# A graph-attention block whose probability transposes move to the next step

**Profiler page.** One profiled execution on the slowest core, in us unless ns is written; L12 is line 12 of the kernel. 1 busy time (PEld: TensorE's weight loads), 2 busy tenths in 40 slices (PEclk: granted clock), 3 DMA queues, 4 the chain that ended last, 5 costly groups with the idle time before them and its releaser, 6 DMA issues.

```text
span 1139.4 us, 24203 instructions
## 1 busy us (share of the span) xinstructions
PE 1056.9 (93%) x8460; PEld 826.8 (73%) x8460; DVE 625.1 (55%) x1228; ACT 724.1 (64%) x2631; POOL 386.5 (34%) x391
## 2 busy tenths in 40 slices
PE   6889999989999899998999989999899999999877
PEld 4677777767777677776777767777677777778655
DVE  6645655645655546555456545565465565554443
ACT  4557766747666477665676656676566766677664
POOL 1224324424334244232343332442323433443332
PEclk9999999999999899998999989999899999999998
DMA  6101111110111101111111111011111111011111
GB/s 223 47 28 39 57 45 44 54 58 29 56 44 41 58 29 56 57 38 49 38 47 57 48 39 57 29 56 57 30 57 38 47 57 57 29 38 39 38 38 38
DMA packets 30459, 56.54 MB, mean 50 GB/s; under 512 B 3456, under 2 KB 3584, under 8 KB 30336
## 3 DMA queue, kind: packets, MB, share of 16 engines
q1 hardware_dynamic: 30336, 54.87, 14.4%
HBM read 38.08 MB, written 16.78 MB: 48 GB/s over the span
## 4 chain that ended last, share of the span: by engine, by line
issue 57%; POOL 20%; PE 15%; DVE 6%; DMA 1%; ACT 1%; POOLq 1%
POOL probs L267 14%; POOL residual L261 5%; PE ps_vo L549 5%; PE ps_qk L549 3%; DVE probs L442 3%; PE ps_quad L633 2%; PE ps_quad L625 2%; PE ps_yt L646 1%; DMA x_in<-in_x 1%; DVE neg_max L447 1%; POOL rstd L254 1%; DVE stats L389 1%; PE ps_ht L657 0%; POOLq L265 0%; DVE inv_sum L452 0%
## 5 line engine op out<-in xcount | busy, mean ns | idle before, releaser
L267 POOL TENSOR_TENSOR probs<-probs,inv_sum 128x512 f32<-128x512 f32 x256 | 272.1, 1081 | 661.8 <-DVE inv_sum L452 661.8
L309 ACT ACTIVATE probs<-probs,neg_max 128x128 f32<-128x128 f32 x1024 | 396.8, 393 | 148.1 <-DVE neg_max L447 148.1
L442 DVE SCALAR_TENSOR_TENSOR probs<-ps_quad,mask_bias 128x512 f32<-128x512 f32 x256 | 174.2, 681 | 112.4 <-PE ps_quad L625 101.9
L549 PE MATMUL ps_qk<-ht_hi,wqkv_hi 128*128 128x512 f32 x496 | 217.3, 438 | 1.5 <-DVE ht_lo L413 1.5
L413 DVE SCALAR_TENSOR_TENSOR ht_lo<-ps_ht,ht_hi 128x512 fp32r<-128x512 f32 x61 | 42.2, 692 | 296.6 <-ACT ht_hi L342 296.6
L336 ACT ACTIVATE pt<-ps_quad 128x512 f32<-128x512 f32 x256 | 144.1, 591 | 95.6 <-PE ps_quad L633 95.6
L633 PE MATMUL ps_quad<-identity,probs 128*128 128x128 f32 x1024 | 162.6, 282 | 42.9 <-POOL probs L267 37.3
L633 PEld LDWEIGHTS ps_quad<-identity,probs 128*128 128x128 f32 x1024 | 119.8, 142 | 111.4 <-POOL probs L267 92.9
L549 PE MATMUL ps_qk<-ht_lo,wqkv_hi 128*128 128x512 f32 x496 | 199.6, 402 | 0.0
L549 PE MATMUL ps_qk<-ht_hi,wqkv_lo 128*128 128x512 f32 x496 | 198.8, 401 | 0.0
L309 ACT ACTIVATION_READ_ACCUMULATOR probs<-probs,neg_max 128x1 f32 x1024 | 196.5, 192 | 0.0
(11 more groups left out here) (74 smaller groups left out, 1198.2 us busy)
## 6 DMA issues: line engine op xcount, KB each, us to landing
residual<-in_x SPq DMA_DIRECT2D x66, 256.0 KB, 2.6
out<-residual SPq DMA_DIRECT2D x64, 256.0 KB, 2.7
x_in<-in_x SPq DMA_DIRECT2D x62, 256.0 KB, 2.8
probs<-in_w_qkv SPq DMA_DIRECT2D x1, 1024.0 KB, 6.6
pt<-in_w_qkv SPq DMA_DIRECT2D x1, 1024.0 KB, 8.9
qt<-in_w_qkv SPq DMA_DIRECT2D x1, 1024.0 KB, 9.8
kt<-in_w_proj SPq DMA_DIRECT2D x1, 1024.0 KB, 12.0
out_bias<-in_b_proj SPq DMA_DIRECT2D x1, 256.0 KB, 7.6
```

Source lines behind the costliest of these rows:

```text
L267: nc.gpsimd.tensor_tensor(by_head(probs[:, j, :]), by_head(probs[:, j, :]), inv_sum[:, heads].unsqueeze(2).to_broadcast([P, CHUNKS, N]), A ...
L309: last = nc.scalar.activation(tile, tile, ACT.Exp, bias=neg_max[:, at:at + 1], scale=-1.0, accum_out=row_sum[:, at:at + 1])
L442: nc.vector.scalar_tensor_tensor(out=by_head(probs[:, j, :]), in0=by_head(ps_quad[j][:, :]), scalar=-SCALE, in1=mask_bias[:, :].unsqueeze( ...
L549: done = nc.tensor.matmul(out_tile, s(k), m(k), start=(first and k == ks[0] and n == 0), stop=(last and k == ks[-1] and n == 2))
```

**Starting point.**

| | us |
|---|---|
| Median of 3 runs | 1142.89 (1141.44 to 1143.6) |
| The profiled execution | 1141.17, span 1139.4 |
| TensorE matmuls busy | 1056.9 (93% of the span) |
| TensorE weight loads busy | 826.8 (73%) |
| ScalarE busy | 724.1 (64%) |
| VectorE busy | 625.1 (55%) |
| GpSimd busy | 386.5 (34%) |

**Computes.**

```python
h = jnp.maximum(_layernorm(x, axis=-1), 0.0)          # x: (64, 128, 512)
qkv = (h @ Wqkv + bqkv).reshape(b, n, 3, 16, 32)      # Wqkv: (512, 1536)
q, k, v = jnp.transpose(qkv, (2, 0, 3, 1, 4))
mask = adj + jnp.eye(n) > 0                           # adj: (128, 128)
scores = jnp.einsum('bhnd,bhmd->bhnm', q, k) * 32 ** -0.5
scores = jnp.where(mask, scores, finfo.min)
attn = jax.nn.softmax(scores, axis=-1)
y = jnp.einsum('bhnm,bhmd->bhnd', attn, v)            # heads put back together
out = x + y @ Wproj + bproj
```

**Patch.** The attention of a batch is spread over three steps. Step a does scores, mask and softmax of batch a; step a+1 does its four probability transposes in one run, the copies of them to pt, and P.V at the end; step a+2 splits y into its halves, runs the output projection and adds the residual. TensorE's order in a step becomes scores(a), K, projection(a-2), transposes(a-1), V(a), row transposes, Q, P.V(a-1). The probabilities and the softmax statistics get two slots. A transpose run now also waits until the scores of the current batch have been read from the same bank, and the scores no longer wait for the copies of the transposes of the batch just before but for those of two batches before. On VectorE the residual add moves behind the masks; on ScalarE the four copies of the transposes move between the third and the fourth exponential quad, and the copy of the rows moves ahead of that of Q. After the last step one more round of transposes, P.V and projection runs. The diff is cut where only a slot index is added.

```diff
@@ -79,10 +83,10 @@
         kt = sb("kt", [P, 2, CHUNKS, GROUP * N])
         v = sb("v", [P, 2, E])
 
-        probs = sb("probs", [P, QUADS, CHUNKS * N])
-        neg_max = sb("neg_max", [P, HEADS])
-        row_sum = sb("row_sum", [P, HEADS])
-        inv_sum = sb("inv_sum", [P, HEADS])
+        probs = sb("probs", [P, 2, QUADS, CHUNKS * N])
+        neg_max = sb("neg_max", [P, 2, HEADS])
+        row_sum = sb("row_sum", [P, 2, HEADS])
+        inv_sum = sb("inv_sum", [P, 2, HEADS])
         pt = sb("pt", [P, QUADS, CHUNKS * N])
         yt_hi = sb("yt_hi", [P, CHUNKS, N], F32R)
         yt_lo = sb("yt_lo", [P, CHUNKS, N], F32R)
...
@@ -279,13 +283,13 @@
                 if attention:
                     if not opening:
                         bias_previous(i, t)
-                    normalise_probs(a, 0)
+                    normalise_probs(a, 0, t % 2)
+                    normalise_probs(a, 1, t % 2)
                 if front:
                     inverse_std(4 * i + t, t % 2)
                 if attention:
-                    normalise_probs(a, 1)
-                    normalise_probs(a, 2)
-                    normalise_probs(a, 3)
+                    normalise_probs(a, 2, t % 2)
+                    normalise_probs(a, 3, t % 2)
 
             def attention_step(i, t, par):
                 step(i, t, par, False, False, True, False)
...
@@ -350,26 +354,25 @@
 
             def step(i, t, par, front, middle, attention, opening):
                 m, a = 4 * (i - 1) + t, 4 * (i - 2) + t
+                started = a if isinstance(a, int) else BATCHES
                 if attention:
-                    if not opening:
-                        yt_high(a - 1)
-                    exp_quad(a, 0)
+                    if started >= 2:
+                        yt_high(a - 2)
+                    exp_quad(a, 0, t % 2)
                 if middle:
                     keep_k(m, i, t, par)
                 if attention:
-                    exp_quad(a, 1)
-                    exp_quad(a, 2)
+                    exp_quad(a, 1, t % 2)
+                    exp_quad(a, 2, t % 2)
+                    if started >= 1:
+                        for j in range(QUADS):
+                            pt_quad(a - 1, j)
+                    exp_quad(a, 3, t % 2)
                     keep_v(a, t % 2)
-                    exp_quad(a, 3)
-                    pt_quad(a, 0)
-                    pt_quad(a, 1)
+                if front:
+                    ht_high(i, t, par)
                 if middle:
                     keep_q(m, i, t, par, attention)
-                if attention:
-                    pt_quad(a, 2)
-                    pt_quad(a, 3)
-                if front:
-                    ht_high(i, t, par)
                 if isinstance(i, int):
                     for piece in {(0, 1): (K_FIRST,), (0, 3): (Q_FIRST, K_REST, Q_REST),
                                   (1, 0): (V_ALL,), (1, 1): (PROJ_ALL,)}.get((i, t), ()):
...
@@ -379,6 +382,9 @@
                 step(i, t, par, False, False, True, False)
 
             pipeline(act, step, attention_step)
+            yt_high(BATCHES - 2)
+            for j in range(QUADS):
+                pt_quad(BATCHES - 1, j)
             yt_high(BATCHES - 1)
 
         @block.vector
...
@@ -436,20 +442,20 @@
                 nc.vector.tensor_scalar(mask_bias[:, :], mask_bias[:, :], 1.0, -MASKED, ALU.subtract, ALU.mult).then_inc(mask_step, 1)
                 dve.wait_ge(mask_step, 3)
 
-            def masked_max(a, j):
+            def masked_max(a, j, slot):
                 dve.wait_ge(scores_in_psum, 4 * a + j + 1)
-                wait(dve, pt_in_psum, 4 * a + j - 3)
-                nc.vector.scalar_tensor_tensor(out=by_head(probs[:, j, :]), in0=by_head(ps_quad[j][:, :]), scalar=-SCALE,
+                wait(dve, pt_in_psum, 4 * a + j - 7)
+                nc.vector.scalar_tensor_tensor(out=by_head(probs[:, slot, j, :]), in0=by_head(ps_quad[j][:, :]), scalar=-SCALE,
                                                in1=mask_bias[:, :].unsqueeze(1).to_broadcast([P, CHUNKS, N]),
                                                op0=ALU.mult, op1=ALU.add).then_inc(scores_masked, 1)
                 heads = slice(CHUNKS * j, CHUNKS * (j + 1))
                 dve.wait_ge(scores_masked, 4 * a + j + 1)
-                nc.vector.tensor_reduce(neg_max[:, heads], by_head(probs[:, j, :]), AX_X, ALU.min).then_inc(neg_max_ready, 1)
-
-            def invert_sum(a, j):
+                nc.vector.tensor_reduce(neg_max[:, slot, heads], by_head(probs[:, slot, j, :]), AX_X, ALU.min).then_inc(neg_max_ready, 1)
+
+            def invert_sum(a, j, slot):
                 heads = slice(CHUNKS * j, CHUNKS * (j + 1))
                 dve.wait_ge(exp_ready, 4 * a + j + 1)
-                nc.vector.reciprocal(inv_sum[:, heads], row_sum[:, heads]).then_inc(inv_sum_ready, 1)
+                nc.vector.reciprocal(inv_sum[:, slot, heads], row_sum[:, slot, heads]).then_inc(inv_sum_ready, 1)
 
             def add_residual(b, slot):
                 dve.wait_ge(proj_in_psum, b + 1)
...
@@ -503,27 +509,26 @@
                         widen_bv()
                         make_mask()
                     return
-                early = isinstance(i, int) and i == 2 and t < 2
-                if not early:
-                    add_residual(a - 2, t % 2)
-                masked_max(a, 0)
-                masked_max(a, 1)
+                started = a if isinstance(a, int) else BATCHES
+                slot = t % 2
+                if started >= 2:
+                    yt_low(a - 2)
+                masked_max(a, 0, slot)
+                masked_max(a, 1, slot)
+                masked_max(a, 2, slot)
+                invert_sum(a, 0, slot)
+                masked_max(a, 3, slot)
+                invert_sum(a, 1, slot)
+                if started >= 2:
+                    add_residual(a - 2, slot)
                 if front:
                     row_stats(i, t)
+                    dve.wait_ge(stats_ready, f + 1)
+                invert_sum(a, 2, slot)
                 if front:
-                    dve.wait_ge(stats_ready, f + 1)
-                masked_max(a, 2)
-                invert_sum(a, 0)
-                masked_max(a, 3)
-                invert_sum(a, 1)
-                if front:
-                    moments(f, t % 2)
-                if not opening:
-                    yt_low(a - 1)
-                invert_sum(a, 2)
-                if front:
+                    moments(f, slot)
                     normalise(i, t)
-                invert_sum(a, 3)
+                invert_sum(a, 3, slot)
                 if front:
                     low_ht(i, t, par)
                 if opening:
...
@@ -533,9 +538,9 @@
                 step(i, t, par, False, True, True, False)
 
             pipeline(dve, step, attention_step)
-            add_residual(BATCHES - 2, (BATCHES - 2) % 2)
-            yt_low(BATCHES - 1)
-            add_residual(BATCHES - 1, (BATCHES - 1) % 2)
+            for b in (BATCHES - 2, BATCHES - 1):
+                yt_low(b)
+                add_residual(b, b % 2)
 
         @block.tensor
         def _(pe):
...
@@ -620,21 +625,23 @@
                 for c in range(CHUNKS):
                     for j in range(QUADS):
                         if c == 0:
-                            wait(pe, pt_ready, 4 * a + j - 3)
+                            wait(pe, scores_masked, 4 * a + j - 3)
+                            wait(pe, pt_ready, 4 * a + j - 7)
                         rows = slice(QUADRANT * j, QUADRANT * (j + 1))
                         done = nc.tensor.matmul(ps_quad[j][:, N * c:N * (c + 1)], qt[rows, par, c, N * t:N * (t + 1)],
                                                 kt[rows, par, c, N * t:N * (t + 1)], start=True, stop=True)
                         if c == CHUNKS - 1:
                             done.then_inc(scores_in_psum, 1)
 
-            def transpose_probs(a, j):
+            def transpose_probs(a, j, slot):
+
                 pe.wait_ge(probs_ready, 4 * a + j + 1)
+                pe.wait_ge(scores_masked, 4 * a + j + 5 if not isinstance(a, int) or a < BATCHES - 1 else 4 * BATCHES)
                 for c in range(CHUNKS):
-                    last = nc.tensor.transpose(ps_quad[j][:, N * c:N * (c + 1)], probs[:, j, N * c:N * (c + 1)], identity[:, :])
+                    last = nc.tensor.transpose(ps_quad[j][:, N * c:N * (c + 1)], probs[:, slot, j, N * c:N * (c + 1)], identity[:, :])
                 last.then_inc(pt_in_psum, 1)
 
-            def pv(i, t):
-                a = 4 * (i - 2) + t
+            def pv(a, slot):
                 if isinstance(a, int) and a == 0:
                     pe.wait_ge(out_bias_ready, 1)
                 pe.wait_ge(v_ready, a + 1)
...
@@ -678,33 +685,37 @@
                 if middle:
                     k_half(i, t, par, 0, attention, opening)
                     k_half(i, t, par, 1, attention, opening)
```

(52 more changed lines are left out.)

**Outcome.** The kernel now needs 5.0% less time.

The changed kernel takes 1084.64 us (median of 3 runs, 1084.26 to 1087.99) against 1142.89 us before: a ratio of 0.9501, 95% interval 0.9469 to 0.9533. It is 58 us faster. The profiled execution took 1087.99 us, with a span of 1086.1 us against 1139.4 us before.

The account below looks back on a forecast made before the run. TensorE was taken to bound the steady part, its only real wait being for the probabilities; about 1.1 us in each of 60 full steps, 66 us off 1143, gives 1077 us; predicted 1078 us, range 1060 to 1110 us.

Parts of the forecast that it names:

- The first term: TensorE, full step: the two gaps before the first and second probability transposes go, about 1.0 us a step.
- The other two: Full step: fewer switches between matmul kinds save 0.1 to 0.3 us; new waits around VectorE cost 0.1 to 0.3 us.
- this product: Whole kernel: about 1.1 us gained in each of 60 full steps, 66 us.
- its parts cancel: End of the kernel: last steps without projections gain a little, and the longer drain gives about as much back.
- The strongest other way of the forecast: VectorE: residual add and normalisation over a microsecond late each, holding V and row transposes; step 17.1 us, total 1165 us; chance 0.10.

**Why the prediction was right.**

**What the change removed.** The prediction said that TensorE sets the time, that its only real wait in a step of 16.75 us is for the scaled probabilities, and that the later transposes end it. That is the main cause of the 58 us: 1.05 us of wait gone from a full step, in most of the steps. It was shown in two ways. After the change a full step takes 15.70 us and no transpose waits for GpSimd. And the kernel before with nothing but the scaling left out, every matmul in its old place, has a step of 15.69 us and took 1084.53 us; the changed kernel took 1084.64 us. That the whole times are so close is in part chance, as other, smaller differences between the two cancel; the step is what shows the cause. The scaling took a whole chain of mask, exponentials, inverse and multiply to come, and TensorE reached the transposes 0.69 us before the first and 0.28 us before the second were ready.

**The size per step.** Forecast were about 1.1 us a full step: about 1.0 us of waits and 0.1 to 0.3 us for the fewer switches between kinds of matmul, less 0.1 to 0.3 us for new waits on VectorE. Measured were 1.05 us. The first term held. The other two came to nothing, and that they cancelled is luck. The switches gave nothing: in the kernel without the scaling the four transpose runs take 0.36, 0.36, 0.44 and 0.35 us, 1.51 us together, and one run of sixteen takes 1.66 us. Transposes come every 0.11 us, and the matmul behind the last of a run 0.03 us after it, so every run that ends ahead of a projection matmul saves 0.08 us, as much as the slow start of the projection behind it costs. What the forecast left out was a second part of the wait itself: a run that had been blocked took 0.41 us instead of 0.36 us, twice a step. 0.69 + 0.28 + 0.05 + 0.05 = 1.07 us. In the trace of before, the weight loads of a blocked transpose run start together with its first matmul (both at 607.36 us), and those of a free one start 0.23 us ahead of it (611.18 and 611.41 us). The Trainium skill, "Perfetto Trace Analysis", section "Tensor Engine Instruction (MATMUL, LD_WEIGHTS)", says that TensorE can pull weight loads ahead of matmuls in flight; the trace agrees, with these 0.23 us.

**The number of steps.** Forecast were 66 us, 1.1 us in each of 60 steps, with the rest of the run taken to even out. The medians are 58 us apart, and the two profiled executions, from which the account can be made, 53.3 us; the 5 us between the two are the scatter of the executions. The term of the forecast that was mis-sized is this product. Three things took from it:

- The wait is not in all 60 steps. In four of them, near the end, it was smaller, which no run here explains (16.49 us before, 15.69 to 15.92 us after), and in the next four, which have no row transposes, a step took about 15.25 us before and after alike. That is 6 us less than forecast.
- At each of the five places where the loop starts anew TensorE stands for about 4 us before and 3.4 us after the change, and its granted clock falls from 1.00 to about 0.5 (the 1.2 GHz level) for some 6 us afterwards. The projection matmuls then come every 0.43 us instead of 0.23 us. Before the change, the slow stretch gave the probabilities time to arrive, so that the first transposes after it did not wait; the loss of a turn over eight ordinary steps was 5.7 us before, 6.7 us after, and 6.6 us in the kernel without the scaling. About 1 us a turn of the gain is lost so, 5 us in all.
- A new wait came in. Q is now the last projection of a step, its copy ends with P.V, and the first scores of a group need it: about 0.65 us at a change of group, 4.6 us between the scores of batches 4 and 52. With Q and the row transposes computed ahead of V, and the copy of Q ahead of those of V and of the rows, the kernel took 1079.15 us; this stretch fell by 4.9 us in it, and the time up to batch 4 by 2.1 us. The forecast had no term for the copy of Q.

The 48 steps from batch 4 to batch 52 show how this adds up: 48 x 1.05 = 50.4 us, less 5 us at the starts of the loop and 4.6 us for the copy of Q, leaves 40.8 us, and 40.9 us were measured. The ends made up for a part of the loss: the stretch from the start to the scores of batch 4 gained 6.1 us, where four steps at the forecast's 1.1 us are 4.4 us, and that from batch 60 to the end gained 3.7 us, where the forecast had its parts cancel.

**The new waits on VectorE.** The forecast allowed 0.1 to 0.3 us a step for the row transposes. There was none: in a full step of the changed kernel the normalised rows are ready at 612.86 us, and the last V matmul issues at 613.29 us. That this margin is thin was shown by a kernel with the transposes cut into three runs, in which the projection ends later: VectorE waits 0.81 us for it ahead of the residual add, V then starts 0.15 us late behind that add, the rows miss TensorE by 0.03 us, and a step takes 16.02 us and the run 1103.66 us. The strongest other way of the forecast, 1165 us by a residual add and a normalisation that come late and hold V and the row transposes, did not come, but this kernel went a part of that way.

**Whether a new place alone would have done.** Not at the end of the step. With the four transposes in one run at the end of their own step, after the projection, the run took 1165.33 us: P.V started 1.10 us late, behind the copies of the transposes out of PSUM. A run ahead of the projection in the same step was not tried. By the times of that kernel it would wait some 0.2 us and leave a step of about 16.1 us, an estimate, against 16.75 us before and 15.70 us after; so the move to the next step is shown to work, but not to be the only way.

**What to carry to other kernels.**

When the bounding engine waits for a chain through three others, put more of its own work between the two ends of the chain, here a whole step, and look at both sides of what is moved: at the end of the same step the wait went on to the next consumer. Price the gain by the steps that really have the wait, and look at steps that run at the lower clock apart, since they may have none. After such a shift look at what now comes last in the step: its copy out of PSUM is the next wait, at the places where the next step needs it at once. A cost and a saving at the two ends of a run of matmuls can cancel, so read both from the trace before a term is made of one.

**What the runs showed of the hardware.**

- In two cases a short wait of TensorE cost more than its length. A blocked transpose run of four took 0.41 us, a free one 0.36 us; scores that had waited some 0.15 us for their operand took 1.60 us instead of 1.10 us to issue.
- Sixteen transposes in a row issue in 1.66 us, four runs of four, with projection matmuls or the row transposes behind them, in 1.51 us.
- The table of the changed kernel around 368 us, where the loop starts anew, by stretch (us, busy of PE, PEld, DVE, ACT and POOL, granted clock, DMA share, GB/s):

```profile
364.00:368.00 4.00, 3.65 (x44) 2.61 (x42) 0.69 (x1) 1.25 (x3) 2.04 (x2) 1.00 0.22 69
368.00:370.90 2.90, 0.00 (x0) 0.00 (x0) 0.69 (x1) 0.60 (x1) 0.00 (x0) 0.96 0.01 3
370.90:377.00 6.10, 6.07 (x40) 5.12 (x41) 3.65 (x6) 1.65 (x8) 0.00 (x0) 0.50 0.01 3
377.00:390.00 13.00, 13.00 (x97) 10.51 (x97) 5.63 (x13) 9.03 (x32) 5.93 (x6) 0.98 0.20 62
```

TensorE issues no matmul for about 3 us, then runs at the 1.2 GHz level for 6 us, and is back at 2.4 GHz. The pitch of the 512-column matmuls is 0.43 us and 0.23 us at the two levels. The Trainium skill, "TensorE: Matmul & The Clock Gate", section "Wait — 56ns, not 53.3ns?", gives 426.7 ns and 215.7 ns for back-to-back matmuls of 512 columns; the trace agrees at the lower level (427 ns) and shows 233 ns at the upper, some 17 ns more. What the 17 ns are is not shown here.
